# A second mixture in two halves instead of three thirds, its last collection moved into the next layer's projection

**Profiler page.** The page is one execution under the profiler, slowest core; times in us unless marked ns, Lnnn a source line. Parts: engine busy times, 40 slices in busy tenths (PEclk is TensorE's granted clock), DMA queues, the critical chain, the costliest instruction groups (busy, mean ns, idle before and its releaser), DMA issues. The chain is left out here.

```text
span 2455.0 us, 39279 instructions
## 1 busy us (share of the span) xinstructions
PE 1758.3 (72%) x11580; PEld 1265.5 (52%) x11580; DVE 965.1 (39%) x2563; ACT 736.7 (30%) x1825; POOL 592.1 (24%) x718
## 2 busy tenths in 40 slices
PE   3699983656995539993395568777875199896694
PEld 2455542322552439993353436777774044564683
DVE  1166655552543422224774553233443201553100
ACT  1255551036543004441022012222221054551051
POOL 0000000010100432225400677144252500220414
PEclk8699995867656559996597569989997599655596
DMA  1390000500002017772100137999995200000283
GB/s 40 120 291 8 1 2 8 194 6 5 2 2 53 21 41 219 226 229 64 27 1 7 41 101 237 295 282 316 291 317 177 57 3 0 1 2 1 65 267 85
DMA packets 291392, 252.00 MB, mean 103 GB/s; under 512 B 27907, under 2 KB 269285, under 8 KB 291160
## 3 DMA queue, kind: packets, MB, share of 16 engines
q1 hardware_dynamic: 210738, 169.55, 23.6%
q10 hardware_dynamic: 60800, 40.64, 5.4%
q0 software_dynamic: 19712, 40.01, 5.3%
HBM read 184.13 MB, written 66.87 MB: 102 GB/s over the span
## 5 line engine op out<-in xcount | busy, mean ns | idle before, releaser
L2964 PE MATMUL moe_bank<-moe_xT,moe_w 128*128 128x128 f32 x1344 | 188.7, 299 | 73.9 <-issue 57.8
L2964 PEld LDWEIGHTS moe_bank<-moe_xT,moe_w 128*128 128x128 f32 x1344 | 174.2, 210 | 84.2 <-issue 73.1
L2836 POOL DMA_INDIRECT moe_got<-slots_out,moe_slot_back x144 | 154.9, 1076 | 244.3 <-issue 167.1
L2826 POOL DMA_INDIRECT slots_in<-moe_xtok,moe_slot x144 | 149.2, 1036 | 78.4 <-issue 43.6
L3185 DVE COPY moe_xT<-moe_bank 128x512 f32<-128x512 f32 x84 | 58.0, 691 | 230.3 <-PE moe_bank L2952 230.3
L1729 PE MATMUL expert_y_ps<-expert_w,expert_hid 128*90 128x128 f32 x1024 | 122.8, 273 | 0.0
L1761 ACT ACTIVATE expert_hid<-expert_hid_ps,moe_b1T 128x180 f32<-128x180 f32 x256 | 84.3, 412 | 120.9 <-PE expert_hid_ps L1717 120.9
L3046 ACT ACTIVATE moe_act_g<-moe_bank 128x512 f32<-128x512 f32 x84 | 50.2, 597 | 227.6 <-PE moe_bank L2964 227.6
L281 ACT ACT_TABLE_LOAD x11 | 14.1, 1283 | 335.2 <-PEq L80 335.2
L1729 PEld LDWEIGHTS expert_y_ps<-expert_w,expert_hid 128*90 128x90 f32 x1024 | 113.6, 159 | 0.1
L566 POOL TENSOR_TENSOR h<-h,lstm_h1T 128x64 f32<-128x64 f32 x45 | 20.9, 464 | 340.8 <-DVE lstm_h1T L542 340.8
(11 more groups left out here) (540 smaller groups left out, 3871.7 us busy)
## 6 DMA issues: line engine op xcount, KB each, us to landing
moe_w<-in_L_ffn_W SPq DMA_DIRECT2D x252, 192.0 KB, 3.9
expert_w<-in_L_ffn_w SPq DMA_DIRECT2D x128, 256.0 KB, 3.5
slots_in<-zeros SPq DMA_DIRECT2D x1, 21504.0 KB, 78.1
moe_rows<-slots_in SPq DMA_DIRECT2D x84, 256.0 KB, 4.6
slots_out<-moe_y ACTq DMA_DIRECT2D x84, 256.0 KB
moe_w<-in_L_ffn_W ACTq DMA_DIRECT2D x84, 192.0 KB
sink_gates<-gate_rows SPq DMA_DIRECT2D x6, 1920.0 KB, 8.2
experts_w<-in_L_ffn_W SPq DMA_DIRECT2D x16, 514.0 KB
```

The costliest lines, as they stand in the source:

```text
L2826: pool.indirect_dma_start(out=slots_in, out_offset=bass.IndirectOffsetOnAxis(ap=slot[:, j, t:t + 1], axis=0), in_=xtok[:, j, :], in_offset ...
L2836: pool.indirect_dma_start(out=got[j % GOT][:, t, :], out_offset=None, in_=slots_out[h], in_offset=bass.IndirectOffsetOnAxis(ap=slot_back[: ...
L2964: mm = pe.matmul(up_ps[p][f][:, b * P:(b + 1) * P], w[r][:, b, f * P:(f + 1) * P], xT[p][:, b * P:(b + 1) * P], start=True, stop=True)
```

**Starting point.**

| | us |
|---|---|
| median of 3 runs | 2463.1 |
| profiled execution | 2456.51 |
| span of the profile | 2455.0 |
| TensorE busy | 1758.3 (72%) |
| VectorE busy | 965.1 (39%) |
| ScalarE busy | 736.7 (30%) |
| GpSimd busy | 592.1 (24%) |
| 84 groups: up products (L2964), TensorE busy | 188.7 |
| gathers of the mixture (L2836), GpSimd busy, 144 of them | 154.9 |
| q, k, v projections (L904 and L909), TensorE busy in the stretch 1500 to 2300 | 68.1 and 60.9 |

**Task.**

```python
# L2_ffn: E = 64 experts, K = 6, D = F = 128
def _swiglu_ffn(x, wg, wu, wd):
    return jax.nn.silu(x @ wg) * (x @ wu) @ wd
# n = layernorm(h); logits = n @ Wr; the 6 best experts of each token, gates = softmax over the 6
# h = h + n + sum of the 2 shared experts + sum over the 6 of gate * _swiglu_ffn(n, Wg[e], Wu[e], Wd[e])
# L3_attn: n = layernorm(h); for each of q, k, v: gelu_tanh(n @ W1 + b1) @ W2 + b2 (v with an outer gelu)
```

**Modification.** The mixture runs over two parts of three chunks. Blocks are rounded up to a group of four and no longer to a ring of groups, so a part has ceil((1440 x 6 + 127 x 64) / 512) = 33 groups, 66 in all (before: 7 rounds of 4 groups a part). The ring of row and weight buffers has five places instead of four, and SyncE's loop over groups is unrolled. The sum of the six one-hot vectors of a token is three additions instead of one strided reduction. The last part is no longer collected in the mixture's program: the attention's norm and projections are cut at chunk 3, and the second half's gathers, mixing and adding run in the program that projects the first half. Norm and projection of the second half follow. The projections' loops are unrolled as well.

```diff
-PARTS2 = 3
-RING2 = 4
+CUT2 = (3, 3)
+PARTS2 = len(CUT2)
+RING2 = 5
 def part_blocks(E):
-    group = RING2 * GROUP2
-    return -(-((NTOK // PARTS2) * TOP2 + (P - 1) * E) // (P * group)) * group
+    return [-(-(chunks * LC * TOP2 + (P - 1) * E) // (P * GROUP2)) * GROUP2 for chunks in CUT2]
+class Collected:
...
+    def fetch(self, pool, rows):
+        for at, j in enumerate(self.tiles):
+            if at >= self.GOT:
+                pool.wait_ge(self.mixed, at - self.GOT + 2)
+            for t in range(TOP2):
+                pool.indirect_dma_start(out=self.got[at % self.GOT][:, t, :], out_offset=None, in_=self.source,
+                                        in_offset=bass.IndirectOffsetOnAxis(ap=self.slot_back[:, j, t:t + 1], axis=0),
+                                        bounds_check=rows - 1, oob_is_err=False).then_inc(self.fetched[at % self.GOT], 16)
...
 # swiglu_moe, VectorE
-                dve.tensor_reduce(both[h % 2][:, mine, :], oh[h % 2][:, mine, :, :].rearrange("p q t e -> p q e t"), AX_X, ALU.add)
+                ones = oh[h % 2][:, mine, :, :]
+                dve.tensor_tensor(half_oh[:], ones[:, :, 0:TOP // 2, :], ones[:, :, TOP // 2:TOP, :], ALU.add)
+                dve.drain()
+                dve.tensor_tensor(both[h % 2][:, mine, :], half_oh[:, :, 0, :], half_oh[:, :, 1, :], ALU.add)
+                dve.drain()
+                dve.tensor_tensor(both[h % 2][:, mine, :], both[h % 2][:, mine, :], half_oh[:, :, 2, :], ALU.add)
...
-            for j in range(NTT - NTP, NTT):
-                mixes(j)
-                if j % QT == 0 and j > NTT - NTP:
-                    add(j // QT - 1)
-            add(NLC - 1)
...
 # mlp_projection(nc, k, name, jobs, weights, src, chunks, last=None, rows=0)
+            last.stage(c, rows[0])
+            BACK = len(last.tiles)
+            due = lambda at: PER + 1 + (at * (2 * PER)) // BACK
...
+                last.fetch(pool, rows[1])
...
 # self_attention_mlp
-        yield from mlp_projection(nc, k, "qkv3", [(dst, *weights[4 * j:4 * j + 4], j == 2) for j, dst in enumerate((q, km, v))], k.n)
+        cut = last.tiles[0] // QT
+        layernorm(nc, k, "ln7a", k.h, k.n, ahead=loads, chunks=(0, cut))
+        mlp_projection(nc, k, "qkv3a", jobs, tiles, k.n, (0, cut), last, rows)
+        layernorm(nc, k, "ln7b", k.h, k.n, chunks=(cut, NLC))
+        mlp_projection(nc, k, "qkv3b", jobs, tiles, k.n, (cut, NLC))
```

More of the change, by code:

```diff
@@ L205, in behind, with layernorm @@
         pass
-def layernorm(nc, k, name, src, dst, gamma=None, beta=None, onto=None, ahead=()):
+def layernorm(nc, k, name, src, dst, gamma=None, beta=None, onto=None, ahead=(), chunks=(0, NLC)):
     AHEAD = 2
+    lo, count = chunks[0], chunks[1] - chunks[0]
     with Core(nc, name) as c:
@@ L214, in layernorm @@
         inv = [c.sb(f"inv{p}", [P, LC]) for p in range(2)]
-        xc = c.ps("xc", [P, NLC, BANK])
+        xc = c.ps("xc", [P, count, BANK])
         var = [c.ps(f"var{p}", [P, BANK]) for p in range(2)]
@@ L247, in _ @@
                 centre(i)
-            for i in range(NLC):
-                if i + AHEAD < NLC:
+            for i in range(count):
+                if i + AHEAD < count:
                     centre(i + AHEAD)
@@ L270, in add @@
                     dve.wait_ge(normed, i + 2)
-                    dve.tensor_tensor(onto[:, ts(i, LC)], onto[:, ts(i, LC)], dst[:, ts(i, LC)], ALU.add)
-            for i in range(NLC):
+                    dve.tensor_tensor(onto[:, ts(lo + i, LC)], onto[:, ts(lo + i, LC)], dst[:, ts(lo + i, LC)], ALU.add)
+            for i in range(count):
                 scale(i)
@@ L276, in _ @@
                     add(i - 1)
-            add(NLC - 1)
+            add(count - 1)
         @block.scalar
@@ L292, in shift @@
                 act.wait_ge(scaled, i + 2)
-                act.activation(dst[:, ts(i, LC)], part[i % 2][:], ACT.Identity, bias=gb[:, 1:2]).then_inc(normed, 1)
+                act.activation(dst[:, ts(lo + i, LC)], part[i % 2][:], ACT.Identity, bias=gb[:, 1:2]).then_inc(normed, 1)
             square(0)
             square(1)
-            for i in range(NLC):
+            for i in range(count):
                 p = i % 2
@@ L304, in _ @@
                 act.activation(inv[p][:], log[p][:], ACT.Exp, scale=-0.5).then_inc(rooted, 1)
-                if i + 2 < NLC:
+                if i + 2 < count:
                     square(i + 2)
@@ L309, in _ @@
             if gamma is not None:
-                shift(NLC - 1)
+                shift(count - 1)
 def lstm(nc, k, W0, U0, b0, W1, U1, b1, slots):
@@ L875, in _, with mlp_weights, mlp_projection @@
             turn_result(PAIRS - 1)
-def mlp_projection(nc, k, name, jobs, src):
+def mlp_weights(c, jobs):
     HID = jobs[0][1].shape[1] // P
-    with Core(nc, name) as c:
[L882 to L886, removed]
+    w1, w2 = c.sb("w1", [P, len(jobs), HID, P]), c.sb("w2", [P, len(jobs), HID, P])
+    b1, b2 = c.sb("b1", [P, len(jobs), HID]), c.sb("b2", [P, len(jobs)])
+    loads = [pair for j, (_, W1, B1, W2, B2, _) in enumerate(jobs) for pair in (
+        (w1[:, j, :, :].rearrange("d f m -> d (f m)"), W1), (w2[:, j, :, :], W2.rearrange("(f p) d -> p f d", p=P)),
+        (b1[:, j, :], B1.rearrange("(f p) -> p f", p=P)), (b2[:, j:j + 1], B2.rearrange("(d o) -> d o", o=1)))]
+    return (w1, w2, b1, b2), loads
+def mlp_projection(nc, k, name, jobs, weights, src, chunks, last=None, rows=0):
+    w1, w2, b1, b2 = weights
+    HID = w1.shape[2]
+    STEPS = [(j, i) for j in range(len(jobs)) for i in range(*chunks)]
+    PER = chunks[1] - chunks[0]
+    with Core(nc, name) as c:
         hid = [c.sb(f"hid{f}", [P, LC]) for f in range(HID)]
@@ L890, in mlp_projection, with _ @@
         hid_done, hid_ready, out_done, out_read = (c.sem(n) for n in ("hid_done", "hid_ready", "out_done", "out_read"))
+        if last is not None:
+            last.stage(c, rows[0])
+            BACK = len(last.tiles)
+            due = lambda at: PER + 1 + (at * (2 * PER)) // BACK
         block = c.block()
+        if last is not None:
+            @block.gpsimd
+            def _(pool):
+                last.fetch(pool, rows[1])
         @block.tensor
         def _(pe):
[L895 to L905, removed]
-                    pe.wait_ge(out_read, n + 1)
[L907 to L910, removed]
@@ new lines, in _ @@
+            for n, (j, i) in enumerate(STEPS):
+                for f in range(HID):
+                    if f >= 2:
+                        pe.wait_ge(hid_ready, HID * n + f)
+                    elif n >= 1:
+                        pe.wait_ge(hid_ready, HID * n + 1)
+                    pe.matmul(hid_ps[f % 2][:, 0:LC], w1[:, j, f, :], src[:, ts(i, LC)], start=True,
+                              stop=True).then_inc(hid_done, 1)
+                if n >= 1:
+                    pe.wait_ge(out_read, n + 1)
+                for f in range(HID):
+                    pe.wait_ge(hid_ready, HID * n + f + 2)
+                    mm = pe.matmul(out_ps[:, 0:LC], w2[:, j, f, :], hid[f][:], start=(f == 0), stop=(f == HID - 1))
+                mm.then_inc(out_done, 1)
+                if last is not None:
+                    for at in range(BACK):
+                        if due(at) == n:
+                            last.turn_back(pe, k, at)
@@ L912, in _ @@
+            if last is not None:
+                for at in range(BACK):
+                    if due(at) >= len(STEPS):
+                        last.turn_back(pe, k, at)
         @block.scalar
@@ L915, in _ @@
             act.drain()
[L916 to L920, removed]
-                        act.wait_ge(out_done, n + 1)
[L922 to L927, removed]
+            for n, (j, i) in enumerate(STEPS):
+                dst, outer = jobs[j][0], jobs[j][5]
+                for f in range(HID):
+                    act.wait_ge(hid_done, HID * n + f + 2)
+                    if n >= 1:
+                        act.wait_ge(out_done, n + 1)
+                    act.activation(hid[f][:], hid_ps[f % 2][:, 0:LC], ACT.Gelu_apprx_tanh,
+                                   bias=b1[:, j, f:f + 1]).then_inc(hid_ready, 1)
+                if j != 1:
+                    act.wait_ge(out_done, n + 2)
+                    act.activation(dst[:, ts(i, LC)], out_ps[:, 0:LC], ACT.Gelu_apprx_tanh if outer else ACT.Identity,
+                                   bias=b2[:, j:j + 1]).then_inc(out_read, 1)
         @block.vector
@@ L931, in _, with masked_keys @@
             km = jobs[1][0]
-            with dve.Fori(0, NLC) as i:
-                dve.wait_ge(out_done, NLC + i + 2)
+            def masked_keys(n, i):
+                dve.wait_ge(out_done, n + 2)
                 for e in range(2):
@@ L937, in _, with behind_step, self_attention_mlp @@
                 ins.then_inc(out_read, 1)
-def self_attention_mlp(nc, k, weights):
+            def behind_step(n, final):
+                for at in range(BACK):
+                    step = due(at) - 1
```

(165 more changed lines are left out.)

20 lines of the change are left out of this document (10 added, 10 removed).

**After the run.** Faster: a run takes 5.8% less time than it did.

After the change the median of four runs is 2322.09 us (2318.58 to 2324.08) against 2462.58 us before: ratio 0.9424, interval 0.9407 to 0.9441, 140.5 us less. The forecast was 2,357 us with a range from 2,332, so the gain was 140.5 us where 107 were expected.

What follows compares the result with a forecast made beforehand. The prediction took the DMA engines to bound the expert stretch. Savings of 83 us for padding, 11 for routing and 13 in the tail summed to 107 us, giving 2,357 us, range 2,332 to 2,388.

Steps and rivals of the forecast that it cites:

- less padding: Expert stretch of the second mixture: 18 groups less, each moving weights, rows and result even when padded, save 18 x 4.6 = 83 us.
- the DMA engines set the pace: Expert stretch of the second mixture: DMA engines limit it, with share 0.99 at 301 GB/s and TensorE busy 79 of 100 us.
- a ring of five has little to add: Expert stretch: a fifth buffer place adds little where the DMA engines never idle; no gain was counted.
- routing: Before the expert groups: one round less and a cheaper one-hot sum let shared experts and groups start earlier, counted as 11 us.
- the tail: Last store to the end of the attention's projections: 218 us before, 203 after; 15 us saved, less 2, so 13.
- a round of counting: Routing: one of three rounds of counting and placing goes away, some 7 us by estimate.
- the sum of one-hot vectors: Routing: the strided sum of 2.74 us becomes three unstrided additions of about 1.7 us together, six times, so 6 us.
- the end of the half projection: Tail: GpSimd's 72 gathers, 99 us plus 7 to mix and add, set that program's end at 106; the projection needs 62.
- The two half norms: Tail: the attention's norm is cut into two halves, each taken as 13 us.
- The second half's projection: Tail: after the second half norm, the projection of that half takes 62 us.
- a colder clock: Tail: a colder clock at the second half costs 2 us of the 15 saved.
- the forecast's 218 us before: Tail before the change: from the last store at 1878.9 to the projections' end near 2097.5, 218 us.

**Why the prediction fell short.**

- **The main cause, less padding, held.** Every group moves its weights, rows and result whether its blocks are full or not, and two halves need 66 groups where three thirds needed 84. The forecast took 18 groups at the old pace of 4.6 us, 83 us. With 84 groups put back into the changed kernel it took 70.2 us more (2392.32 against 2322.09 us), 3.90 us for each. That is half of the gain of 140.5 us; the groups' whole stretch fell from 386.3 to 280.2 us. The other half is what the changed kernel wins with 84 groups as before: 69.4 us (2392.32 against 2461.68).
- **The step that failed: "the DMA engines set the pace", so that a ring of five has little to add.** It was read from a DMA share of 0.99 in 100 us of the groups' stretch. There the two hardware queues held 58.2 and 30.1% and GpSimd's gathers 10.1%, and the share is a sum over queues that reaches 1.10 in a stretch after the change, at 365 instead of 301 GB/s. In 40 us without gathers the hardware queues stood at 92.8% before and at 98.1% after; over the groups' whole stretch they stood at 89.0 and 92.6%, and the bytes per second rose from 296 to 328 GB/s. The Trainium skill (Perfetto Trace Analysis, Identifying the Most-Contended Engine) calls occupancy misleading for DMA because there are 16 engines, and goes by the HBM utilization, that is by the bytes moved; this trace agrees, since 0.99 left room for 21% more bytes per second.
- **What held the engines back was the issue of transfers, by the loop and by the ring.** SyncE issues a group's rows and three of its weights one after another, at best 4.11 us a group in the loop (0.38 + 0.85 + 2.68 + 0.20) and about 1 us more at each turn of four groups; unrolled, 3.73 us (0.43 + 0.75 + 2.51 + 0.04). Weights moreover wait for their place in the ring. With SyncE's loop unrolled alone the kernel before took 2442.13 us, 19.5 less; with a ring of four the changed kernel took 2334.66 us, 12.6 more. The forecast put the ring at nothing and did not look at the unrolled loop at all. That SyncE is the link is read from its timelines; with the loop unrolled TensorE's mean granted clock in the groups rose from 0.93 to 0.97 as well, and its share in the 19.5 us was not separated. Counted on 84 groups the two edits are, by an estimate from these runs, 19.5 + 12.6 x 84 / 66 = 36 us; with 13 for routing and 22 for the tail that makes 71 us, against the 69.4 us measured at 84 groups, and with 70 for the groups taken away 141 us.
- **A regular bubble points to the same two causes.** Before, every fourth step from one group to the next took 5.9 us in the mean and the other three 4.3. The Trainium skill (Perfetto Trace Analysis, Optimization Strategy) says that the same gap repeating on an engine that should be saturated can mean too few buffers. The trace agrees in part: the pattern of one in four faded with the loop unrolled and the ring still of four (means of the four places 4.0 to 5.0 us), and the fifth place brought its 12.6 us besides.
- **Routing came out near its size:** the groups begin 13.1 us earlier. The forecast's two terms, 7 us for a round of counting and 6 us for the sum of one-hot vectors, make 13; it counted 11. The sum's own gain was 0.93 us times six.
- **The tail was right in its mechanism, and too small.** GpSimd's 72 gathers, 1.38 us apart, do set the end of the half projection beside them: 105 us from that program's first product to the end of the last addition, 106 forecast. The two half norms took 11.4 us each and not 13. The second half's projection took 62.3 us from its first product to its last result, at a mean granted clock of 0.98, the same as over both halves before; the 2 us taken off for a colder clock were not lost. And the forecast's 218 us before ended with the last product, where 221.0 pass to the attention. So 21.7 us were won, 13 forecast. With the collection put back into the mixture's program the kernel took 2372.98 us, 50.9 more: a half leaves 24 more gathers to its end than a third did, 33 us at 1.38 us each, and moving the collection wins these back and the 22 us besides.
- **A loss that was not foreseen** lies where the second half's groups begin. The first half's results can be gathered only after its last store, yet the order of the work has VectorE mix the first tile in the second half's third group. Waits from 1615 to 1642 after the change:

```profile
DVE moe_mix L3314 <- DMA moe_got<-slots_out,moe_slot_back: 10.1, 1, 10.1
...
PE moe2x_bank L3084 <- DVE moe2x_hid L3304: 9.7, 1, 9.7
```

VectorE waits 10.1 us for the six gathers of that tile with the next product's input queued behind it, and TensorE 9.7 us for that. One step from group to group takes 15.3 us there. That mixing a tile later would win it back was not tried.

**What to carry to other kernels.**

Where data are padded to blocks that are moved whole, count the blocks that a cut into parts costs before counting what the overlap of parts wins: here a third part cost 18 groups of about 4 us. A DMA share near 1 is no proof that the engines are full: split it by queue, and read how long the issuing engine needs for one round, because a loop turn or a wait for a ring's place in that chain is paid in every round. Work that must wait for a last store can go beside the next layer's first half, at the price of one more norm and program start.

**What the runs showed of the hardware.**

- In a loop with addresses in registers, three transfers of weights took SyncE's queue 2.68 us at their shortest and the next rows came 0.20 us later; with the loop unrolled 2.51 and 0.04 us. In the mean over the groups the weights hardly differ, 2.87 and 2.83 us, and the gap before the next rows does, 0.35 and 0.05 us. The turn added 0.47 us before the next rows and about 0.5 us behind them. The Trainium skill (Advanced Engine Details and Errata, Control Flow Timing) gives about 51 ns for a branch and 108 ns for a compare and branch; the turn measured here is several times that, and the measurement decides. What else it contains no run separated.
- GpSimd's gathers can move along beside full hardware queues: in 1660 to 1740 after the change the hardware queues held 98.9% and the gathers 10.7%, 1.10 in all at 365 GB/s, against 0.99 at 302 GB/s in 1560 to 1600 without gathers. It is not so everywhere: from 1480 to 1560, beside GpSimd's scatters at 13.3%, the hardware queues held 91.2%, at 343 GB/s. What tells the two apart stays open.
